# Audio-tower megakernel on eight cores: each tile of the first three LayerNorms in a PSUM bank of its own, squares taken per tile, and four changes to the second chunk

## The chip, the cores and the metric

One Trainium2 chip, eight cores on two dies. Every core computes one of the eight sequences of the batch; the cores share nothing but weights that each loads for itself. The metric is device microseconds of the slowest core, the median of three runs. A core has TensorE (PE, matmul), VectorE (DVE), ScalarE (ACT), GpSimd (POOL) and SyncE (SP, which here only issues DMAs).

## The reference

For one sequence `x` of 750 tokens by 128 channels, three blocks follow each other:

```python
# 1: token block
h = silu(conv1d(x.T, w_compress))                # 128 -> 64
h = silu(conv1d(h, w_main, padding=1))           # 64 -> 64, three taps
h = conv1d(h, w_expand).T                        # 64 -> 128
y = layer_norm(h + x, g, b)                      # LayerNorm 1
y = layer_norm(gelu(y @ w_ff1.T) @ w_ff2.T + y)  # LayerNorm 2
h = max_pool(y, 3 tokens, stride 1)              # 748 tokens
# 2: causal linear attention, 8 heads of 16, with decay
n = _layernorm(h)                                # LayerNorm 3
q, k, v = elu(q)+1, elu(k)+1, v  of  n @ qkv_w.T
log_lambda = cumsum(log(0.9 + 0.1 * sigmoid(n @ decay_w.T)))
num = q_t . sum_{s<=t}(k_s v_s decay_s);  den = q_t . sum_{s<=t}(k_s decay_s)
h = h + rmsnorm((num / den) @ out_w.T)
# 3: experts, 2 groups of 4, top-2 inside the chosen group, and a shared one
f = _layernorm(h)                                # LayerNorm 4
h = h + shared_swiglu(f) + sum_e comb_e * (swiglu(f) @ expert_out[e].T)
```

## The kernel before

A core cuts its 748 output tokens in two chunks of three tiles of 128 tokens. The second chunk needs from the first the last pooled columns, the running sum of the log decays and the running state of the attention. Both chunks go through the same list of named steps, `STEPS` (`compress conv ln1 y ff1 ln2 z pool ln3 hn v qk ktm cum`, then `s0 ... t2` of the attention, `at out res f gate`, `h0` to `h3` of the hidden layers, `shared cnt e0` to `e5` of the experts). Each engine has a generator `steps(c)` for each chunk, and a string in `ORDERS` (lines 92 to 97) tells for each engine which chunk's generator goes next; `w` is a third generator for the splitting of weights into high and low parts. Between engines only semaphores order the work, and each engine runs its own queue strictly in order.

What stands around the change:

- **Fills.** `keep_busy(c, name)` (line 367) issues `FILLS[c][name]` matmuls on zeros, 128x256 in the fast fp32r form, into a bank that is free at that step (`FREE_BANK`). Their results are never read. They stand in PE's queue just before a step's real matmuls.
- **LayerNorm 1 to 3.** `residual` (line 402) puts the centred residual into PSUM by a matmul with `center`, `projected` (line 408) adds the projected branch; for LayerNorm 3 `bias("eps", 3)` (line 414) and line 480 do the two. The three tiles lie side by side in one bank, 130 columns each, and the last matmul of the three raises `pe_ln` once. ACT takes the square of each tile with its row sum (`square`, line 706), POOL the power -0.5 (line 327), DVE multiplies (`normalise`, line 926), PE turns the result (`to_cm`, line 391), and ACT or DVE copies it out (lines 743, 934, 941).
- **Log decays.** In `cum` PE adds up the logs of a chunk by matmuls (lines 525, 527); the second chunk first adds the three tiles of the first.
- **State.** `turn` (lines 572, 576, 580) multiplies the queries with the state of the tiles before. In the second chunk each of its three tiles does so with the last state of the first chunk (line 572) and with its own (line 576).
- **Routing.** `route` steps on DVE (lines 1068 to 1105) choose experts; ACT gives them one exponential (line 792), which needs another activation table than the SiLU of the hidden layers (line 799).

```python
def square(n, width):
    act.wait_ge(s["pe_ln"], n + 1)
    for j in range(TILES):
        last = A(junk[c][:, j, 0:width], bank(c, (2, 1, 3)[n], j * width, (j + 1) * width), ACT.Square,
                 scale=D ** -0.5, accum_out=var[c][:, j:j + 1])
    last.then_inc(s["var_ready"], 1)
```

## Time and profile before

| | us |
|---|---|
| median of 3 runs, slowest core | 103.97 (103.74 to 104.11) |
| the profiled execution's own time | 104.12 |
| its span, slowest core (core 6) | 102.3 |
| spans of the eight cores | 101.3 to 102.3 |
| PE busy in the span | 96.6 (94%), 688 matmul instructions |
| DVE, ACT, POOL busy | 62.4, 46.1, 35.9 |
| granted clock, mean of each core | 0.995 to 1.000 |

A timeline row gives the start of a run of equal instructions from the span's start, how long they take together, engine, line, operation, output and inputs, and their count; in brackets the idle time before them and what ended it. A matmul on fp32 operands is two instructions. Rows of PE overlap, since a matmul is counted until its last column has drained: what a row costs the queue is the start of the next row less its own start.

### The profile page before, as it was taken

Reading aid. Unit: us, or ns where it says so; the run is one execution under the profiler, and the core shown is the slowest. Engines: PE = TensorE matmul, PEld = TensorE weight load, DVE = VectorE, ACT = ScalarE, POOL = GpSimd, SP = SyncE. Lnnn points to the kernel's source line nnn. Section 1 sums busy time; section 2 is a strip of 40 time slices with the busy share of each in tenths; the row PEclk is TensorE's granted clock in tenths of the full one; section 3 lists DMA queues with packets and bytes.
Section 4 is the critical chain, followed back from the end, with each engine's and each line's share of the span. In section 5 each row is a group of like instructions: output and inputs, shape, how many; then the busy total and the mean of one; then the engine's idle time right before and its main releaser. Section 6 shows DMA issues by size and latency. Waiting matters only on the chain.

```text
span 102.3 us, 1894 instructions; the slowest of 8 cores (101.3 to 102.3 us)
## 1 busy us (share of the span) xinstructions
PE 96.6 (94%) x688; PEld 79.2 (77%) x688; DVE 62.4 (61%) x202; ACT 46.1 (45%) x137; POOL 35.9 (35%) x60
## 2 busy tenths in 40 slices
PE   4999999999999999999999989999999999999960
PEld 4944779889859656787548979999899889888850
DVE  4603268690379878686596944994664697408281
ACT  5033579138774343572311049255079656133600
POOL 4700301404970077003023030333303297407780
PEclk9999999999999999999999999999999999999999
DMA  2989920000000000000000000000000000000011
GB/s 18 276 196 263 317 91 6 0 0 0 0 6 6 0 0 0 0 0 6 0 0 0 0 6 0 0 0 0 0 3 0 6 3 26 26 0 0 0 51 48
DMA packets 1750, 3.47 MB, mean 34 GB/s; under 512 B 205, under 2 KB 1483, under 8 KB 1613
## 3 DMA queue, kind: packets, MB, share of 16 engines
q1 hardware_dynamic: 1597, 3.25, 11.9%
q10 hardware_dynamic: 144, 0.11, 0.4%
q8 instruction: 5, 0.08, 0.4%
q14 instruction: 4, 0.03, 0.1%
HBM read 2.97 MB, written 0.38 MB: 33 GB/s over the span
## 4 chain that ended last, share of the span: by engine, by line
PE 88%; DVE 6%; ACT 1%; issue 1%; DVEq 0%
PE PS L367 17%; PE PS L540 7%; PE PS L683 5%; PE PS L685 5%; PE PS L684 5%; PE PS L402 4%; PE PS L561 3%; PE PS L634 3%; PE PS L635 3%; PE PS L639 3%; PE PS L391 3%; PE PS L653 3%; PE PS L580 2%; PE PS L424 2%; PE PS L408 2%; PE PS L555 2%
## 5 line engine op out<-in xcount | busy, mean ns | idle before, releaser
L367 PE MATMUL PS<-busy 128*128 128x256 f32 x145 | 24.5, 307 | 1.5 <-DVE busy L839 1.5
L367 PEld LDWEIGHTS PS<-busy 128*128 128x128 f32 x145 | 20.5, 203 | 2.2 <-DVE busy L839 1.5
L327 POOL TENSOR_TENSOR rstd<-var,weights 128x3 f32<-128x3 f32 x6 | 5.2, 866 | 23.0 <-ACT squares L706 23.0
L318 POOL TENSOR_TENSOR w_lo<-split_staged,w_hi 128x384 fp32r<-128x384 f32 x8 | 8.1, 1022 | 6.3 <-DVE w_hi L914 6.3
L826 ACT ACTIVATE scores<-PS,comb 128x128 f32<-128x128 f32 x20 | 5.7, 368 | 9.2 <-PE PS L685 9.2
L683 PE MATMUL PS<-w_hi,h_hi 128*128 128x512 f32 (+1 forms) x26 | 9.9, 379 | 0.0
L684 PE MATMUL PS<-w_lo,h_hi 128*128 128x512 f32 (+1 forms) x26 | 9.8, 377 | 0.0
L685 PE MATMUL PS<-w_hi,h_lo 128*128 128x512 f32 (+1 forms) x26 | 9.8, 377 | 0.0
L993 DVE TENSOR_TENSOR scores<-PS,weights 128x512 f32<-128x512 f32 x12 | 7.7, 686 | 2.0 <-PE PS L540 1.9
L1119 DVE SCALAR_TENSOR_TENSOR held<-PS,comb,held 128x128 f32<-128x128 f32 x12 | 4.1, 345 | 7.0 <-PE PS L685 6.9
L540 PE MATMUL PS<-q_own,k 64*128 64x512 f32 x24 | 7.6, 641 | 0.0
L926 DVE TENSOR_TENSOR normed<-PS,rstd 128x384 f32<-128x384 f32 x6 | 3.3, 554 | 5.3 <-POOL rstd L327 5.3
L706 ACT ACTIVATE squares<-PS 128x130 f32<-128x130 f32 x18 | 4.8, 275 | 3.3 <-PE PS L480 3.0
L347 POOL TENSOR_TENSOR scores<-scores 128x256 f32<-128x256 f32 x5 | 3.7, 735 | 5.6 <-ACT scores L826 5.6
L685 PEld LDWEIGHTS PS<-w_hi,h_lo 128*128 128x128 f32 x26 | 4.9, 188 | 1.0
L684 PEld LDWEIGHTS PS<-w_lo,h_hi 128*128 128x128 f32 x26 | 4.9, 188 | 0.8
L683 PEld LDWEIGHTS PS<-w_hi,h_hi 128*128 128x128 f32 x26 | 4.9, 188 | 0.8
L634 PE MATMUL PS<-f_hi,w_hi 128*128 128x384 f32 x16 | 5.5, 342 | 0.0
L635 PE MATMUL PS<-f_hi,w_lo 128*128 128x384 f32 x16 | 5.4, 336 | 0.0
L774 ACT ACTIVATE num<-PS 128x256 f32<-128x256 f32 x6 | 2.3, 380 | 5.1 <-PE PS L561 5.1
L337 POOL TENSOR_TENSOR f_lo<-f,f_hi 128x384 fp32r<-128x384 f32 x2 | 2.0, 1002 | 7.1 <-DVE f_hi L1062 7.1
L341 POOL TENSOR_TENSOR h_lo<-q_exp,h_hi 128x384 fp32r<-128x384 f32 x2 | 2.0, 1008 | 6.4 <-ACT h_hi L802 6.4
(203 smaller groups left out, 225.3 us busy)
## 6 DMA issues: line engine op xcount, KB each, us to landing
split_staged<-wsplit SPq DMA_DIRECT2D x1, 1536.0 KB, 11.0
weights<-wpack SPq DMA_DIRECT2D x1, 705.0 KB, 7.9
out<-held SPq DMA_DIRECT2D x4, 64.0 KB
x<-x_cm SPq DMA_DIRECT2D x1, 192.5 KB, 3.4
x<-x_cm SPq DMA_DIRECT2D x1, 183.5 KB, 4.3
weights<-wpack SPq DMA_DIRECT2D x1, 161.0 KB, 3.3
weights<-wpack ACTq DMA_DIRECT2D x1, 104.0 KB, 3.6
out<-held SPq DMA_DIRECT2D x1, 63.0 KB
```

The costliest lines, as they stand in the source:

```text
L318: TT(w_lo[:, cols], staged[:, cols], w_hi[:, cols].bitcast(F32), ALU.subtract).then_inc(w_low, 1)
L327: TT(rstd[c][:, :], var[c][:, :], w("halfneg"), ALU.pow).then_inc(s["rstd_ready"], 1)
L367: mm(PS[:, CB * c + FREE_BANK[name], 0:BUSY], busy[:, 0:D], busy[:, :], start=True, stop=True)
L540: mm(PS[:, B + 2 + r, :].rearrange("p (a n) -> p a n", a=GH), k[c][rows, tile(j)], q_own[c][rows, :, tile(j)], start=True, stop=True, tile ...
L634: mm(dst, part(name, 0, lo, hi), f_hi[c][:, :], start=True, stop=False)
L635: mm(dst, part(name, 1, lo, hi), f_hi[c][:, :], start=False, stop=False)
L683: mm(dst, hi, part("expert_out", 0, *cols), start=hh == 0, stop=False)
L684: mm(dst, hi, part("expert_out", 1, *cols), start=False, stop=False)
L685: last = mm(dst, lo, part("expert_out", 0, *cols), start=False, stop=hh == 1)
L706: last = A(junk[c][:, j, 0:width], bank(c, (2, 1, 3)[n], j * width, (j + 1) * width), ACT.Square, scale=D ** -0.5, accum_out=var[c][:, j:j ...
L826: last = A(prod[c][k % 2][:, e, :], bank(c, 1, e * D, (e + 1) * D), ACT.Identity, scale=comb[c][:, j, 1, e:e + 1])
L993: V.tensor_tensor(sm[c][j % 2][:, b, :, :], src, causal, ALU.mult).then_inc(s["masked"], 1)
```

## The change

It does six things.

- A chunk's four PSUM banks are dealt out anew: tile j of LayerNorms 1 to 3 lies in bank 1 + j, with bank 0 left for convolution, feed-forward and the turned result. Each tile's last matmul raises `pe_ln`, and each of ACT's three squares waits for its own tile. The one bias matmul of LayerNorm 3 (390 columns) becomes three of 130, and the turn of `h` moves from `ln3` behind it, into `hn`.
- The second chunk's `cum` adds one summed tile of the first chunk's logs, which POOL makes by two additions, in place of three tiles.
- The second chunk's states carry the first chunk's last state (one more addition on DVE), so that two of three matmuls on line 572 go.
- The second chunk's exponential and the routing steps behind it move from before the hidden layers to behind them; one table load goes.
- `ORDERS` is a new set of strings for all four engines.
- `FILLS` is a new table. Its `pool` entries, 10 and 21, have no call any more, since the call in `pool` is gone; 109 fills are issued where there were 145.

```diff
 ORDERS = dict(
-    PE="00w101010010100100010100100010110001010100111110010011001101000111101101110110111",
+    PE="00w101010011001010110010001000010001010011110010100111001110000101111101111010111",
...
 FILLS = [
-    dict(compress=14, y=9, ln2=3, z=3, pool=2, ln3=2, hn=14, v=3, ktm=6, cum=2, s0=1, f=24, gate=4, h0=1, cnt=3, e0=1),
-    dict(y=18, ln2=1, pool=5, cum=1, out=4, f=11, gate=6, h0=1, e5=6),
+    dict(compress=13, conv=1, y=1, ff1=10, pool=10, ln3=5, hn=11, ktm=3, cum=5, at=2, out=4, f=2, gate=1, cnt=2, e0=8, e1=5),
+    dict(conv=3, ff1=7, z=3, pool=21, ln3=3, hn=2, cum=2, s0=2, out=4, f=2, h1=2, e5=6),
 ]
...
+                    if name == "ktm" and c == 0:
+                        pool.wait_ge(s["log_ready"], 1)
...
+                        TT(logl_sum[:, :], logl[0][:, 0, :], logl[0][:, 1, :], ALU.add).then_inc(logl_summed, 1)
...
                 def projected(src, name):
                     lo, hi = WCOLS[name]
                     for j in range(TILES):
-                        last = mm(PS[:, B + b, j * NC1:(j + 1) * NC1], src[:, tile(j)], W[0:HALF + 1, lo:hi],
-                                  start=False, stop=j == TILES - 1, skip_group_check=True)
-                    last.then_inc(s["pe_ln"], 1)
+                        mm(PS[:, B + 1 + j, 0:NC1], src[:, tile(j)], W[0:HALF + 1, lo:hi], start=False,
+                           stop=True).then_inc(s["pe_ln"], 1)
...
-                keep_busy(c, "pool")
-                pe.wait_ge(b_split, 8)
-                bias("eps", 3)
                 yield "pool"
                 keep_busy(c, "ln3")
+                pe.wait_ge(b_split, 8)
+                for j in range(TILES):
+                    mm(PS[:, B + 1 + j, 0:NC1], ones2[:, :], brow_r[:, BROW["eps"][0]:BROW["eps"][0] + NC1], start=True,
+                       stop=False)
...
-                to_tm(h[c], 0, "pe_htm")
                 yield "ln3"
                 keep_busy(c, "hn")
+                to_tm(h[c], 0, "pe_htm")
...
                 if c:
-                    pe.wait_ge(S["log_ready"][0], 1)
-                earlier = [(0, j, 0) for j in range(TILES)] if c else []
+                    pe.wait_ge(logl_summed, 2)
+                    mm(place, w("ones"), logl_sum[:, :].unsqueeze(1).broadcast_to([D, TILES, HEADS]), start=True,
+                       stop=False, skip_group_check=True)
...
-                    if c:
-                        pe.wait_ge(S["state_ready"][0], state_steps(TILES - 1))
+                    if c and j == 0:
+                        pe.wait_ge(S["state_ready"][0], state_steps(0, TILES - 1))
                         mm(place, q[c][:, tile(j)], state[TILES - 1][:, :], start=first, stop=False, skip_group_check=True)
...
                 def square(n, width):
-                    act.wait_ge(s["pe_ln"], n + 1)
                     for j in range(TILES):
-                        last = A(junk[c][:, j, 0:width], bank(c, (2, 1, 3)[n], j * width, (j + 1) * width), ACT.Square,
+                        act.wait_ge(s["pe_ln"], TILES * n + j + 1)
+                        last = A(junk[c][:, j, 0:width], bank(c, 1 + j, 0, width), ACT.Square,
                                  scale=D ** -0.5, accum_out=var[c][:, j:j + 1])
                     last.then_inc(s["var_ready"], 1)
...
-                    src = tiled(bank(c, (2, 1, 3)[n], 0, TILES * width))[:, :, 0:D]
+                    src = PS[:, CB * c + 1:CB * c + 1 + TILES, 0:D]
...
-                        if j:
-                            dve.wait_ge(s["state_ready"], state_steps(j) - 1)
+                        if c and j == 0:
+                            dve.wait_ge(S["state_ready"][0], state_steps(0, TILES - 1))
+                        if c or j:
+                            dve.wait_ge(s["state_ready"], state_steps(c, j) - 1)
                             V.tensor_tensor(now, now, state[c * TILES + j - 1][:, :], ALU.add).then_inc(s["state_ready"], 1)
...
+                if c == 0:
+                    exponentials()
+                    nc.scalar.preload_act_table_set("silu_and_others")
                 yield "gate"
...
+                if c:
+                    exponentials()
                 yield "shared"
```

How the order moves is seen at three places. Line numbers of the changed kernel are nine to thirty-four higher; L376 is its fill, L400 its turn to channels, L411 the residual, L417 the projected branch, L469 the feed-forward's first matmul.

ACT from the first conv output to the second feed-forward, before:

```order
L719 ACTIVATE conv_out<-PS,weights 64x192 x2
L715 ACTIVATE conv_in<-PS,weights 128x366
L706 ACTIVATE squares,var<-PS 128x130 x3
L719 ACTIVATE conv_out<-PS,weights 64x192
L719 ACTIVATE conv_out<-PS,weights 64x174
L722 ACT_TABLE_LOAD
L729 ACTIVATE ff_hidden<-PS,weights 64x192 x2
L706 ACTIVATE squares,var<-PS 128x130 x6
```

and of the change:

```order
L728 ACTIVATE conv_out<-PS,weights 64x192 x2
L715 ACTIVATE squares,var<-PS 128x130 x3
L724 ACTIVATE conv_in<-PS,weights 128x366
L728 ACTIVATE conv_out<-PS,weights 64x192
L728 ACTIVATE conv_out<-PS,weights 64x174
L731 ACT_TABLE_LOAD
L715 ACTIVATE squares,var<-PS 128x130 x3
L738 ACTIVATE ff_hidden<-PS,weights 64x192 x2
```

The first chunk's squares of LayerNorm 1 now stand ahead of the second chunk's conv input, and the second chunk's squares ahead of the first chunk's GELU (`ff_hidden`).

PE from the turn of the first chunk's LayerNorm 3 to its values, before:

```order
L367 MATMUL PS<-busy 128x256 x14
L391 MATMUL PS<-weights,normed 128x128 x3
L367 MATMUL PS<-busy 128x256 x3
L414 MATMUL PS<-brow_r,ones 128x408
L497 MATMUL PS<-weights,n_0 128x136 x3
```

and of the change:

```order
L376 MATMUL PS<-busy 128x256 x11
L405 MATMUL PS<-weights,h 128x128 x3
L400 MATMUL PS<-weights,normed 128x128 x3
L376 MATMUL PS<-busy 128x256 x3
L488 MATMUL PS<-brow_r,ones 128x130 x3
L492 MATMUL PS<-weights,h 128x130 x3
L422 MATMUL PS<-brow_r,ones 128x408
L508 MATMUL PS<-weights,n_0 128x136 x3
```

The second chunk's LayerNorm 3 (L488, L492) now stands ahead of the first chunk's values (L508); before it stood behind the first chunk's scores.

PE from the first chunk's output projection to its LayerNorm 4 (`f_normed`), before:

```order
L600 MATMUL PS<-weights,at_cm 128x128 x3
L540 MATMUL PS<-q_own,k 128x512 x2
L555 MATMUL PS<-vd,k_tm 128x136
L561 MATMUL PS<-scores,vd 32x128 x8
L540 MATMUL PS<-q_own,k 128x512 x2
L555 MATMUL PS<-vd,k_tm 128x136
L561 MATMUL PS<-scores,vd 32x128 x8
L572 MATMUL PS<-state,q 128x136
L580 MATMUL PS<-weights,num 128x68 x2
L367 MATMUL PS<-busy 128x256 x24
L391 MATMUL PS<-weights,f_normed 128x128 x3
```

and of the change:

```order
L609 MATMUL PS<-weights,at_cm 128x128 x3
L376 MATMUL PS<-busy 128x256 x2
L549 MATMUL PS<-q_own,k 128x512 x4
L564 MATMUL PS<-vd,k_tm 128x136
L570 MATMUL PS<-scores,vd 32x128 x8
L549 MATMUL PS<-q_own,k 128x512 x2
L376 MATMUL PS<-busy 128x256 x2
L400 MATMUL PS<-weights,f_normed 128x128 x3
```

All of the second chunk's scores (L549) now stand behind the first chunk's output projection, one of its attention steps (L564, L570) and its first turn go behind `f_normed`, and 2 fills stand where 24 stood.

## Rows read from the trace of the kernel before

**Rows 1.** The page, its first part: busy time of the engines.

```profile
PE 96.6 (94%) x688; PEld 79.2 (77%) x688; DVE 62.4 (61%) x202; ACT 46.1 (45%) x137; POOL 35.9 (35%) x60
```

**Rows 2.** The page, the chain that ended last, by engine and by line.

```profile
PE 88%; DVE 6%; ACT 1%; issue 1%; DVEq 0%
PE PS L367 17%; PE PS L540 7%; PE PS L683 5%; PE PS L685 5%; PE PS L684 5%; PE PS L402 4%; PE PS L561 3%; PE PS L634 3%; PE PS L635 3%; PE PS L639 3%; PE PS L391 3%; PE PS L653 3%; PE PS L580 2%; PE PS L424 2%; PE PS L408 2%; PE PS L555 2%
```

**Rows 3.** The page, the costliest group: the fills.

```profile
L367 PE MATMUL PS<-busy 128*128 128x256 f32 x145 | 24.5, 307 | 1.5 <-DVE busy L839 1.5
```

**Rows 4.** Timeline of PE: the first fills, a long run later, its next row.

```profile
1.52 3.36 PE L367 MATMUL PS<-busy 128*128 128x256 f32 x14 [1.52 <-DVE busy L839]
...
17.05 2.39 PE L367 MATMUL PS<-busy 128*128 128x256 f32 x18
19.28 0.49 PE L391 MATMUL PS<-weights,normed 128*128 128x128 f32 x3
```

**Rows 5.** Timeline of PE: prices of matmuls that change.

```profile
22.02 0.34 PE L414 MATMUL PS<-brow_r,ones 128*128 128x390 f32 x1
...
46.15 0.79 PE L527 MATMUL PS<-logl,weights 128*128 128x24 f32 x6
46.79 0.38 PE L525 MATMUL PS<-logl,weights 128*128 128x24 f32 x2
...
63.13 0.39 PE L572 MATMUL PS<-state,q 128*128 128x136 f32 x2
63.36 0.39 PE L576 MATMUL PS<-state,q 128*128 128x136 f32 x2
...
70.90 0.44 PE L660 MATMUL PS<-bexp_r,counts_cm 128*128 128x128 f32 x3
```

**Rows 6.** Timeline of PE and of ACT: LayerNorm 1 of the first chunk.

```profile
9.94 0.94 PE L408 MATMUL PS<-weights,conv_out 65*128 65x130 f32 x6
...
10.92 0.28 ACT L706 ACTIVATE squares<-PS 128x130 f32<-128x130 f32 x1 [0.29 <-PE PS L408]
...
11.44 0.28 ACT L706 ACTIVATE squares<-PS 128x130 f32<-128x130 f32 x1
...
13.60 0.49 PE L391 MATMUL PS<-weights,normed 128*128 128x128 f32 x3
```

**Rows 7.** Timeline of ACT: table load, GELU of the first chunk, squares.

```profile
13.39 1.28 ACT L722 ACT_TABLE_LOAD   x1
15.45 0.84 ACT L729 ACTIVATE ff_hidden<-PS,weights 64x192 f32<-64x192 f32 x2 [0.78 <-PE PS L458]
16.32 0.28 ACT L706 ACTIVATE squares<-PS 128x130 f32<-128x130 f32 x1
...
17.33 0.28 ACT L706 ACTIVATE squares<-PS 128x130 f32<-128x130 f32 x1
```

**Rows 8.** Timeline of PE: first scores, then the second chunk's LayerNorm 3.

```profile
33.23 1.13 PE L540 MATMUL PS<-q_own,k 64*128 64x512 f32 x4
34.29 0.94 PE L480 MATMUL PS<-weights,h 128*128 128x130 f32 x6
```

**Rows 9.** Timeline of DVE and of PE: LayerNorm 4 of the first chunk.

```profile
53.31 0.87 DVE L1031 SCALAR_TENSOR_TENSOR held<-o_scaled,rrms,held 128x128 f32<-128x128 f32 x3
...
56.15 0.86 DVE L1047 TENSOR_SCALAR f_normed<-held,f_mv,f_rstd 128x128 f32<-128x128 f32 x3 [0.96 <-POOL f_rstd L334]
...
58.23 0.49 PE L391 MATMUL PS<-weights,f_normed 128*128 128x128 f32 x3
```

**Rows 10.** Timeline of PE: first expert unit; the second chunk's shared expert.

```profile
71.36 0.40 PE L683 MATMUL PS<-w_hi,h_hi 128*128 128x512 f32 x1
...
84.58 0.54 PE L649 MATMUL PS<-weights,counts 128*128 128x128 f32 x3
```

**Rows 11.** Timeline of PE: matmuls that each raise a semaphore, one that doesn't.

```profile
61.74 0.51 PE L639 MATMUL PS<-f_lo,w_hi 128*128 128x384 f32 x2
62.08 0.34 PE L634 MATMUL PS<-f_hi,w_hi 128*128 128x384 f32 x1
```

More of the change, by code:

```diff
@@ L459, in steps @@
                 last.then_inc(s["pe_ff1"], 1)
-                residual(y[c], 0, 1)
+                residual(y[c], 0)
                 yield "ff1"
@@ L518, in steps @@
                 if c:
-                    pe.wait_ge(S["log_ready"][0], 1)
-                earlier = [(0, j, 0) for j in range(TILES)] if c else []
-                earlier += [(c, j, j + 1) for j in range(TILES - 1)]
-                for n, (of, j, first) in enumerate(earlier):
-                    if (of, j) == (c, 0):
-                        pe.wait_ge(s["log_ready"], 1)
-                        mm(place, w("tri"), logl[c][:, :, :], start=n == 0, stop=False, skip_group_check=True)
-                    rows = rows_of(of, j)
-                    last = mm(place[:, first:TILES, :], w("ones", p1=rows),
-                              logl[of][0:rows, j, :].unsqueeze(1).broadcast_to([rows, TILES - first, HEADS]),
-                              start=(of, j) == (0, 0) and c == 1, stop=(of, j) == (c, TILES - 2), skip_group_check=True)
+                    pe.wait_ge(logl_summed, 2)
+                    mm(place, w("ones"), logl_sum[:, :].unsqueeze(1).broadcast_to([D, TILES, HEADS]), start=True,
+                       stop=False, skip_group_check=True)
+                pe.wait_ge(s["log_ready"], 1)
+                mm(place, w("tri"), logl[c][:, :, :], start=c == 0, stop=False, skip_group_check=True)
+                for j in range(TILES - 1):
+                    last = mm(place[:, j + 1:TILES, :], w("ones"),
+                              logl[c][:, j, :].unsqueeze(1).broadcast_to([TILE, TILES - 1 - j, HEADS]),
+                              start=False, stop=j == TILES - 2, skip_group_check=True)
                 last.then_inc(s["pe_cum"], 1)
@@ L718, in steps @@
                 for p, a, b in token_halves(n_front):
-                    last = A(h2[c][0:HALF, a:b], PS[p:p + HALF, CB * c + 1, 0:b - a], ACT.Silu, bias=vec("main", p, p + HALF))
+                    last = A(h2[c][0:HALF, a:b], PS[p:p + HALF, CB * c, 0:b - a], ACT.Silu, bias=vec("main", p, p + HALF))
                 last.then_inc(s["h2_ready"], 1)
@@ L736, in steps @@
                 square(2, NC1)
-                act.wait_ge(s["pe_htm"], 1)
-                A(held[c][:, :, :], tiled(bank(c, 0, 0, WIDE)), ACT.Identity).then_inc(s["held_ready"], 1)
                 if c == 0:
@@ L741, in steps @@
                 yield "ln3"
+                act.wait_ge(s["pe_htm"], 1)
+                A(held[c][:, :, :], tiled(bank(c, 0, 0, WIDE)), ACT.Identity).then_inc(s["held_ready"], 1)
                 act.wait_ge(s["pe_y"], 3)
```

92 lines of the change are left out of this document (56 added, 36 removed).

## The prediction

> **What bounds the kernel now.** I read the page first. PE is busy for 94% of the span, the other engines for 35 to 61% [rows 1], and the chain that ended last lies on PE for 88% of the span [rows 2]. That looks like a kernel bound by matmul work, but the heaviest line of that chain, 17% of the span, is the fills, whose results nobody reads [rows 2, 3]. So a second reading was needed: what does a fill cover, and is the next real matmul ready when the last fill is issued? The timeline prices a fill: 18 of them from 17.05 to 19.28, 0.124 us each [rows 4]. 145 of them are 18 us of PE's queue. Where a fill covers a wait it costs nothing; where it runs past the wait, it is the bound. The clearest place is LayerNorm 4 of the first chunk: DVE is through with the normalised tiles at 57.01, and PE turns them at 58.23, because 24 fills stand ahead [rows 9]. 1.2 us are lost there to fills alone. In front, up to the first scores at 33.23 [rows 8], the bound is the chain of chunk 0 through its LayerNorms: matmuls, squares on ACT, power on POOL, product on DVE, turn on PE, copy. PE's real work fits in that chain's gaps. Behind it real matmuls fill most of PE's time.
>
> The profiled execution took 104.12 us with a span of 102.3 us, so 1.8 us lie outside the span; the median of the runs is 103.97, 0.15 below it. The sum is made against 104.12 and then moved by that 0.15.
>
> **PE's work, priced.** Each number is a start less the start before it, or a difference of two rows.
>
> - Fills: 109 are issued for 145. 36 x 0.124 = -4.5 us [rows 4].
> - Second chunk's `cum`: three broadcast matmuls took 0.64 us [rows 5]; two of them go: -0.43.
> - Second chunk's `turn`: a product with the first chunk's state is 0.23 us [rows 5]; two go: -0.46. The DVE addition in their place lies beside other work.
> - LayerNorm 3's bias: one fast matmul of 390 columns lasts 0.34 us, three of 128 columns last 0.44 [rows 5]: +0.10 per chunk, +0.20.
>
> Together PE's queue gets 5.2 us shorter. If nothing new waited, that would be the gain. Fills that go leave the waits they covered, so I walked PE's new queue forward through the rows and asked at each real matmul what it waits for. POOL's two additions for the log sum are small, no row has such a one, and they lie between pieces of the weight split more than 10 us ahead of their reader: 0, with 1 us on either side changing nothing.
>
> **Stretch 1, to the first scores (33.23): +0.25 us.** 16 fills go (-2.0), the second chunk's LayerNorm 3 comes in from behind (+1.3, [rows 8] show 0.94 of it), bias +0.2, so work -0.5; new waits +0.75. Step by step:
>
> - The squares. Before, the first begins at 10.92, when all three tiles are there, and the third at 11.44 [rows 6]. PE delivers a tile every 0.26 us, ACT squares one every 0.26. With a bank and a signal per tile, two of three squares lie beside PE's matmuls: 0.45 us off the chain, and the turn at 13.60 [rows 6] moves to about 13.15. The normalisation over three banks has the same elements; I cost it at nothing.
> - The GELU is late. ACT now has behind the second chunk's conv its table load (1.28) and that chunk's squares (16.32 to 17.33, 1.0) before the first chunk's GELU [rows 7]. The second conv ends near 13.0, its copy at 13.9, the load at 15.2, the squares at 16.1; PE's 10 fills end at about 15.8, so the feed-forward matmul is done at 16.35 and the GELU starts at 16.4 instead of 15.45 [rows 7]: 0.95 late.
> - Half comes back at once. Before, the first chunk's squares of LayerNorm 2 stood behind the second's and began only at 17.33 [rows 7]. That queue is gone: 0.4 late after LayerNorm 2. LayerNorm 3 gains another 0.5 by tiles: 0.1 early.
> - Then the second chunk's bias and LayerNorm 3 stand ahead of the first chunk's values: 0.75 late. Seven fills and a bias behind the turn of k become five fills: 0.25 late at the first scores.
>
> **Stretch 2, to the first expert unit (71.36, [rows 10]): -1.5 us.** Work: 11 fills -1.4, the moved LayerNorm 3 -1.3, `cum` and `turn` -0.9: -3.6. New waits +2.1. PE runs ahead, and the first chunk's output projection comes 1.8 us earlier. But then DVE has the scaling, the first chunk's residual and statistics (from 53.31 to 0.96 ahead of 56.15 before, 1.9, [rows 9]) and the second chunk's masks in one queue, and PE stands for about 1.7 us before the second chunk's second scores and 1.1 us before its third. LayerNorm 4's turn then comes at 55.8 instead of 58.23 [rows 9]: -2.4, the 1.2 of overrun included. By the second chunk's `at` it is -2.0, and 10 fills where 4 stood before the experts give back 0.8.
>
> **Stretch 3, to the second chunk's shared expert (84.58, [rows 10]): -0.6 us.** 9 fills fewer, -1.1; waits +0.5, of which 0.3 before the second chunk's last hidden layer, whose SiLU stands on ACT behind four expert products. The exponential that moved has its table load behind the SiLUs; it ends about 3 us before the experts' sums need it. **Stretch 4** is the same work behind the same six fills: 0.
>
> Sum: 0.25 - 1.5 - 0.6 = -1.85, taken as -1.8. 104.12 - 1.8 = 102.3, against the median 102.2.
>
> **A rule against the change.** Two matmuls that each raise a semaphore start 0.17 us apart, the step of their neighbours that raise none: 61.74 to 62.08 for two [rows 11]. The change raises 12 signals more, and by these rows they cost nothing. The Trainium skill (TensorE: Matmul & The Clock Gate, "The cost: per-tile semaphore tail") says that each increment costs about 26 ns in a tail, one behind the other. By it 12 more would be an estimated 0.3 us. The row speaks for no cost where matmuls of 0.17 us follow each other; it is a rival below.
>
> **Rivals.** A measurement of this kernel tells 0.3% (0.3 us) from no change.
>
> - *Waits don't come back in full* (0.14). My walk puts each new wait at its full length after the latest release I could find. If a third of the 3.3 us falls away: -2.9, 101.1. For it: 5.2 us of work really go. Against: DVE's queue at the second chunk's masks is plain.
> - *The front stays late* (0.18). The overlap by tiles gives less than 0.45 each, since ACT's waits between squares break its rhythm or the tiles don't come fast enough (the change would then not do what it says), and the GELU's 0.95 isn't made good. The 0.95 then stays for the whole chain: -0.7, 103.3; with the three overlaps of 0.5 lost too, +0.3 or so less the part hidden, 104.0. I give half of it to faster, half to no change.
> - *The clock falls* (0.10), the one that ends slower. The first 14 fills take 3.36 us, the 18 later ones 2.39 [rows 4]: 0.24 against 0.13 each, the two levels 1.2 and 2.4 GHz, before and after PE had been at work; the page's mean granted clock doesn't show that start. Of the 5.7 us in which PE is not busy [rows 1], 1.5 lie ahead of the first fill [rows 3] and most of the rest behind the last matmul, so no row tells what pauses of 1 to 2 us do. If the clock drops behind the pauses at the second chunk's scores (49.5 to 56) and stays low for 5 us (the first fills alone show 3.4), 4.5 us of matmuls cost twice: +4.5 less 1.2 that the waits there swallow, so -1.8 + 3.3 = +1.5, 105.5. It decides from 1.5 us of low clock on. Against it: a pause comes with real work before and after it.
> - *The signals cost what the rule says* (0.03): -1.8 + 0.3, 102.5 (worked out above from the rule's figure, an estimate), faster still.
> - *Forecast* (0.55): 102.2, its own range 101.4 to 103.2, from an error of 0.1 to 0.2 us at each of the six or seven waits that I placed.
>
> **How the numbers follow.** Faster: 0.55 + 0.14 + 0.03 + 0.09 = 0.81. Same: 0.08. Slower: 0.10 and the worst of the late front, 0.11. The range from 101.0 to 103.8 leaves out the fallen clock and the ends of the first two rivals, under 2 in 10.
>
> **What would show it.** Right: 109 fills; squares of tile 0 starting while PE is still at the projection of LayerNorm 1; the first chunk's GELU near 16.4; the first scores within 0.5 us of 33.2; the first chunk's turn of LayerNorm 4 near 55.8 with PE idle of 1 us or more before the second chunk's scores, released by DVE; the second chunk's shared expert near 82.7; PE's busy time some 5 us less and the span 1.8 us less. Wrong: fills that take 0.21 us each in the middle of the trace (the clock), first scores past 34.2 (the front), or waits in the scores of under 1 us together (more gain). The prediction fails if the pauses that the fills covered are longer than the work that went.

## The result, and the profile after

The changed kernel takes 102.35 us against 103.97, medians of four runs each: a ratio of 0.983 [0.9807, 0.9854]. 102.2 was predicted. Three of its four runs took 102.03 to 102.45 us; the fourth took 107.31, with one core 5 us behind the others, and here and below such runs count in the medians and not in the ratios. The profiled execution took 102.45 us with a span of 100.7, 1.68 less than before. Its slowest core is core 3; the rows of before are core 6's.

From the page of the changed kernel: busy time of the engines, the chain that ended last by engine, the fills, the wait at the scores.

```profile
PE 93.6 (93%) x648; PEld 75.2 (75%) x648; DVE 63.7 (63%) x203; ACT 44.7 (44%) x136; POOL 37.5 (37%) x62
...
PE 80%; DVE 9%; ACT 5%; issue 2%; POOL 1%; DVEq 0%
...
L376 PE MATMUL PS<-busy 128*128 128x256 f32 x109 | 20.8, 319 | 1.5 <-DVE busy L854 1.5
...
L549 PE MATMUL PS<-q_own,k 64*128 64x512 f32 x24 | 8.2, 639 | 1.3 <-DVE scores L1008 1.3
```

PE is busy for 3.0 us less [rows 1], and its share of the chain that ended last went from 88 to 80% in favour of DVE and ACT [rows 2]: PE now waits for them at places where it didn't. 109 fills are left of 145 [rows 3].

LayerNorm 1 of the first chunk on the changed kernel's timeline (start, duration, engine, operation):

```profile
10.21 0.94 PE L417 MATMUL PS<-weights,conv_out 65*128 65x130 f32 x6
...
10.74 0.28 ACT L715 ACTIVATE squares<-PS 128x130 f32<-128x130 f32 x1 [1.02 <-PE PS L417]
...
11.39 0.27 ACT L715 ACTIVATE squares<-PS 128x130 f32<-128x130 f32 x1
...
13.42 0.54 PE L400 MATMUL PS<-weights,normed 128*128 128x128 f32 x3
```

The first square begins 0.53 us behind the projection's first matmul, while PE is still at it; before, it was 0.98 [rows 6]. The third begins 1.18 behind it instead of 1.50. A reader who compares absolute times is misled here: cores begin the conv at different times (between 6.5 and 7.8 us), and from there cores at full clock run the same, to 0.03 us at the first scores and 0.08 at the end. So from here on I measure from the first conv matmul, 7.54 in the trace of before and 7.81 after.

| from the first conv matmul, us | before | after | change within this stretch | forecast |
|---|---|---|---|---|
| first scores | 25.69 | 26.67 | +0.98 | +0.25 |
| first expert unit | 63.82 | 63.08 | -1.72 | -1.5 |
| second chunk's shared expert | 77.04 | 75.51 | -0.79 | -0.6 |
| start of the last matmul | 91.02 | 89.36 | -0.13 | 0 |

The conv itself started 0.27 later on this core, and what follows the last matmul's start is 0.29 shorter. Front of the changed kernel, PE and ACT and DVE together:

```profile
14.17 1.28 ACT L731 ACT_TABLE_LOAD   x1
15.47 0.28 ACT L715 ACTIVATE squares<-PS 128x130 f32<-128x130 f32 x1
...
16.92 0.85 ACT L738 ACTIVATE ff_hidden<-PS,weights 64x192 f32<-64x192 f32 x2 [0.44 <-PE PS L469]
...
18.00 0.56 DVE L941 TENSOR_TENSOR normed<-PS,rstd 128x384 f32<-128x384 f32 x1 [0.48 <-POOL rstd L328]
...
18.61 0.55 PE L400 MATMUL PS<-weights,normed 128*128 128x128 f32 x3
...
18.91 1.07 PE L376 MATMUL PS<-busy 128*128 128x256 f32 x7
...
19.20 0.68 DVE L949 TENSOR_SCALAR y<-PS,weights 128x384 f32<-128x384 f32 x1 [0.38 <-PE PS L400]
...
19.93 0.55 PE L469 MATMUL PS<-y,weights 128*64 128x192 f32 x4
...
20.33 0.56 DVE L941 TENSOR_TENSOR normed<-PS,rstd 128x384 f32<-128x384 f32 x1 [0.45 <-POOL rstd L328]
20.40 0.94 PE L411 MATMUL PS<-weights,y 128*128 128x130 f32 x6
...
21.18 0.49 PE L400 MATMUL PS<-weights,normed 128*128 128x128 f32 x3
```

The GELU of the first chunk comes at 16.92, or 16.65 with the conv's 0.27 taken off (16.4 was forecast). But look at the end: the first chunk's normalised tiles, begun at 20.33, are turned at 21.18, when PE is through with the second chunk's feed-forward matmuls (19.93) and residual (20.40), which wait for the second chunk's y (19.20 to 19.88). That is a second chain beside the one I followed.

The pause at the second chunk's scores, PE and DVE of the changed kernel:

```profile
49.59 1.13 PE L549 MATMUL PS<-q_own,k 64*128 64x512 f32 x4
51.68 1.63 PE L549 MATMUL PS<-q_own,k 64*128 64x512 f32 x4 [0.96 <-DVE scores L1008]
...
54.67 1.63 PE L549 MATMUL PS<-q_own,k 64*128 64x512 f32 x4 [0.35 <-DVE scores L1008]
...
56.57 0.49 PE L400 MATMUL PS<-weights,f_normed 128*128 128x128 f32 x3
```

```profile
50.38 0.56 DVE L1041 TENSOR_TENSOR o_scaled<-PS,weights 128x384 f32<-128x384 f32 x1 [1.23 <-ACT squares L791]
50.85 1.28 DVE L1008 TENSOR_TENSOR scores<-PS,weights 128x512 f32<-128x512 f32 x2
52.05 0.87 DVE L1048 SCALAR_TENSOR_TENSOR held<-o_scaled,rrms,held 128x128 f32<-128x128 f32 x3
...
53.84 1.28 DVE L1008 TENSOR_TENSOR scores<-PS,weights 128x512 f32<-128x512 f32 x2
55.03 0.85 DVE L1064 TENSOR_SCALAR f_normed<-held,f_mv,f_rstd 128x128 f32<-128x128 f32 x3
```

PE stands where it was said to, released by DVE's masks (L1008). The turn is 1.93 us earlier against the conv than before (50.69 to 48.76); of the absolute time [rows 9], 58.23 to 56.57.

### The profile page after: what moved, and what is told of

It is laid out like the page before. It is cut to its first block, busy times and chain, and to the rows that moved or that the text cites. A ratio compares the mean times of both kernels' runs of the same rounds, so it can differ in the third digit from the quotient of the medians.

```text
span 100.7 us, 1817 instructions; the slowest of 8 cores (99.3 to 100.7 us)
## 1 busy us (share of the span) xinstructions
PE 93.6 (93%) x648; PEld 75.2 (75%) x648; DVE 63.7 (63%) x203; ACT 44.7 (44%) x136; POOL 37.5 (37%) x62
## 4 chain that ended last, share of the span: by engine, by line
PE 80%; DVE 9%; ACT 5%; issue 2%; POOL 1%; DVEq 0%
PE PS L376 13%; PE PS L549 5%; PE PS L692 5%; PE PS L694 5%; PE PS L693 5%; PE PS L570 3%; PE PS L662 3%; PE PS L400 3%; PE PS L643 3%; PE PS L517 3%; PE PS L589 2%; PE PS L417 2%; PE PS L432 2%; PE PS L644 2%; PE PS L411 2%; PE PS L648 2%
## 5 line engine op out<-in xcount | busy, mean ns | idle before, releaser
L376 PE MATMUL PS<-busy 128*128 128x256 f32 x109 | 20.8, 319 | 1.5 <-DVE busy L854 1.5
L376 PEld LDWEIGHTS PS<-busy 128*128 128x128 f32 x109 | 16.3, 207 | 4.5 <-issue 2.4
L328 POOL TENSOR_TENSOR rstd<-var,weights 128x3 f32<-128x3 f32 x6 | 6.1, 1018 | 14.2 <-ACT squares L715 14.2
L549 PE MATMUL PS<-q_own,k 64*128 64x512 f32 x24 | 8.2, 639 | 1.3 <-DVE scores L1008 1.3
L1008 DVE TENSOR_TENSOR scores<-PS,weights 128x512 f32<-128x512 f32 x12 | 7.6, 679 | 0.8 <-PE PS L549 0.8
L340 POOL TENSOR_TENSOR rrms<-ss,weights 128x3 f32<-128x3 f32 x2 | 1.7, 852 | 11.2 <-ACT squares L791 11.2
L549 PEld LDWEIGHTS PS<-q_own,k 64*128 64x128 f32 x24 | 2.7, 184 | 3.4 <-issue 2.6
```

What stands on the lines that cost most here:

```text
L328: TT(rstd[c][:, :], var[c][:, :], w("halfneg"), ALU.pow).then_inc(s["rstd_ready"], 1)
L376: mm(PS[:, CB * c + FREE_BANK[name], 0:BUSY], busy[:, 0:D], busy[:, :], start=True, stop=True)
L549: mm(PS[:, B + 2 + r, :].rearrange("p (a n) -> p a n", a=GH), k[c][rows, tile(j)], q_own[c][rows, :, tile(j)], start=True, stop=True, tile ...
L1008: V.tensor_tensor(sm[c][j % 2][:, b, :, :], src, causal, ALU.mult).then_inc(s["masked"], 1)
```

## The experiments

All kernels compute the whole reference. The first table gives landmarks from the first conv matmul, read from each kernel's trace, on a core whose clock stayed at 2.4 GHz unless noted. They repeat from core to core to less than 0.1 us, so they tell effects that the times cannot. Each row has the median time and the ratio to the kernel before, run beside it.

| kernel | first scores | out projection | LN4 turn, chunk 0 | first expert unit | last matmul's end | time, ratio to before |
|---|---|---|---|---|---|---|
| before | 25.69 | 41.72 | 50.69 | 63.82 | 91.29 | 103.97 |
| after | 26.67 | 40.67 | 48.76 | 63.08 | 89.63 | 102.35, 0.983 |
| e1_last_tile | 27.80 | 41.79 | 49.87 | 64.19 | 90.73 | 103.51, 0.9932 [0.9906, 0.9958] |
| e2_gelu_first | 27.18 | 41.18 | 49.26 | 63.56 | 90.12 | 103.83, 0.9956 [0.9937, 0.9975] |
| e3_values_first | 27.74 | 41.72 | 49.80 | 64.10 | 90.64 | 104.05, 0.9948 [0.9919, 0.9978] |
| e4_no_fills (low clock in front) | 28.95 | 42.94 | 50.68 | 63.68 | 89.94 | 109.4, 1.0262 [1.0236, 1.0288] |
| e5_before_f14 | 25.69 | 41.73 | 49.54 | 62.73 | 90.21 | 103.01, 0.9895 [0.9878, 0.9911] |
| e6_cum_turn_undone | 26.70 | 41.11 | 49.19 | 63.95 | 90.49 | 103.25, 0.9931 [0.9918, 0.9943] |
| e7_masks_first (core 7, the one at full clock) | 26.68 | 40.68 | 49.97 | 64.34 | 90.90 | 107.66, 1.0352 [1.0336, 1.0368] |
| e8_front_fills (core 0, at full clock) | 26.67 | 40.65 | 48.39 | 61.39 | 87.62 | 105.45, 0.9773 [0.9717, 0.9828], see there |
| e9_no_late_fills | 26.68 | 40.67 | 48.75 | 61.70 | 87.98 | 101.28, 0.9729 [0.9714, 0.9744] |
| e10_old_order | 24.53 | 41.41 | 49.63 | 62.56 | 90.54 | 103.32, 0.9935 [0.9917, 0.9953] |
| e11_no_f_fills | 26.67 | 40.66 | 48.40 | 61.40 | 87.66 | 101.03, 0.9704 [0.9677, 0.9731] |
| e12_ff1_six | 26.68 | 40.68 | 48.41 | 61.42 | 87.65 | 101.11, 0.9703 [0.9668, 0.9738] |

**What the tiles are worth: e1_last_tile**

```diff
-  act.wait_ge(s["pe_ln"], TILES * n + j + 1)
+  act.wait_ge(s["pe_ln"], TILES * (n + 1))
```

> The changed kernel, but each square waits for the third tile's matmul; the banks stay. Theory (per-tile squares are worth what the prediction put on them, 0.45 us per LayerNorm of the first chunk): the third square of the first chunk starts 0.4 to 0.5 us later behind its matmuls in each of the three LayerNorms, the first scores come 1.0 to 1.3 us later against the first conv matmul (26.67 us in the changed kernel), and the kernel takes 0.6 to 1.3 us more than the changed one, about 103.2. Rival (late front: the overlap is mostly lost because ACT's rhythm or other work ends later): the first scores move by less than 0.4 us, and the time stays within 0.3 us of 102.35.

The third square of LayerNorm 1 went back from 3.58 to 4.03 and the turn from 5.61 to 6.06, the first scores came 1.13 later, the end 1.10 later. At its place the overlap is worth the 0.45 forecast, and it stays in the kernel to its end. But the three together give 1.13 and not 1.4: the first chunk's turns are 0.45, 0.65 and 1.01 later behind LayerNorms 1, 2 and 3, since in the changed kernel other work on PE already ends last ahead of the second and the third: the first chunk's product ends 0.29 and 0.30 us before its turn there, and 0.05 and 0.06 here.

The edit also shows that the signals cost nothing: here the first square starts 0.98 us behind the projection's first matmul with three signals raised, in the kernel before 0.98 with one [rows 6].

**Which chain holds the front: e2_gelu_first, e12_ff1_six, e3_values_first**

```diff
 e2: PE and ACT orders: chunk 0 ff1 moved ahead of chunk 1 ln1, and
-  ... y=1, ff1=10, ...
+  ... y=1, ff1=8, ...
```

> The changed kernel with the first chunk's feed-forward matmul and its GELU ahead of the second chunk's expand and squares on PE and ACT, as before the change, and 8 fills for 10 ahead of it. Theory (the late GELU is what made the front late by 1.0 us): the GELU starts at once behind its table load, 7.7 us after the first conv matmul instead of 9.1; half of that is lost behind the second chunk's squares, and the first scores come 0.5 to 0.9 us earlier. Rival (the front is held by what stands later: the move of the transposes of h and of the second chunk's LayerNorm 3): the GELU is 1.2 us or more earlier, the first scores by less than 0.3.

The GELU moved 1.44 us earlier, and the first scores came 0.51 *later*: neither theory. The second chunk's squares of LayerNorm 1 now stood behind that GELU, its normalised tiles came 0.51 later (10.70 for 10.19), and everything behind moved by just that. On cores 0, 4, 6 and 7 the clock fell as well: core 0's first scores came at 28.71, its granted clock was 0.50 from 20 to 22 us, behind a stretch from 16 to 18 with PE busy for 0.77 us of 2. The time is set by those cores, so it isn't the order's price alone.

```diff
 e12: on top of e11 below
-  ... ff1=10, ...
+  ... ff1=6, ...
```

> The same with 6 fills for 10 ahead of the first chunk's feed-forward matmul, where in the changed kernel ACT is through with the second chunk's squares at 16.48 and the GELU starts at 16.92. Theory (the front's chain runs through this GELU, and 0.44 us are lost to fills there): the feed-forward matmul comes 0.45 us earlier (8.05 for 8.52 against the first conv matmul), the first scores 0.3 to 0.45 us earlier (26.67 in the changed kernel), and the kernel takes 100.5. Rival (the first scores hang on the second chunk's chain up to its h, which this GELU doesn't set): the feed-forward matmul is early, the first scores move by less than 0.15 us, and the kernel takes the same as the one without these edits.

The rival holds. The feed-forward matmul came at 8.04 for 8.52, the first chunk's normalised tiles of LayerNorm 2 at 12.03 for 12.52, and their turn at the same 13.37 as before the edit, because PE had the second chunk's residual ahead of it. The timeline of PE and DVE in this kernel (core 3, first conv matmul at 7.67) shows that the 0.49 us gained at the product are lost again ahead of the turn:

```profile
19.70 0.56 DVE L941 TENSOR_TENSOR normed<-PS,rstd 128x384 f32<-128x384 f32 x1
...
20.27 0.94 PE L411 MATMUL PS<-weights,y 128*128 128x130 f32 x6
...
21.04 0.49 PE L400 MATMUL PS<-weights,normed 128*128 128x128 f32 x3
21.57 0.68 DVE L956 TENSOR_SCALAR z<-PS,weights 128x384 f32<-128x384 f32 x1 [0.72 <-PE PS L400]
```

So the front hangs on the second chunk: table load, its squares, its y, its feed-forward matmuls and residual, then the first chunk's turn.

```diff
 e3: PE and ACT orders: chunk 1 ln3 moved behind chunk 0 v
```

> The changed kernel with the second chunk's LayerNorm 3 (bias, matmuls, squares) behind the first chunk's values on PE and ACT instead of ahead of them. Theory (the prediction's 0.75 for this step is real and on the chain): the values come 0.6 to 1.0 us earlier, the work stands then between the values and q and k, where the chain to the first scores runs as well, so that the first scores move by less than 0.3 us. Rival (values bind the scores by another way): the first scores come 0.5 us or more earlier. End of the kernel: within 0.3 us of 102.35 by the first, 0.4 or more below by the second.

The values came 0.74 earlier (20.28 for 21.02): the prediction's 0.75 for this step. But the first scores came 1.06 later, as neither said, and the end 1.01 later. ACT and DVE of this kernel (core 0, first conv matmul at 7.80):

```profile
31.32 0.58 ACT L763 ACTIVATE q_exp<-PS,minus 128x384 f32<-128x384 f32 x1 [0.44 <-PE PS L517]
...
31.84 0.56 DVE L941 TENSOR_TENSOR normed<-PS,rstd 128x384 f32<-128x384 f32 x1 [1.60 <-POOL rstd L328]
...
32.32 0.54 DVE L981 SCALAR_TENSOR_TENSOR q<-q_exp,PS 128x384 f32<-128x384 f32 x1
```

The exponential for q waits for PE, where the second chunk's LayerNorm 3 now stands ahead of the q matmuls: it is 0.72 later than in the changed kernel (23.52 for 22.80). Then q itself, on DVE, is 1.1 later (24.52 for 23.41), since DVE stands 1.60 us for POOL and then multiplies the second chunk's tiles first. I had reckoned with PE alone; two engines' queues hold the scores up.

**Tiles or order: e10_old_order**

```diff
 e10: on the changed kernel, the four ORDERS strings of the kernel before, and
+ dict(compress=14, y=5, z=3, ln3=2, hn=9, v=3, ktm=6, cum=2, s0=1, f=14, gate=4, h0=1, cnt=3, e0=1),
+ dict(y=14, ln3=5, cum=1, out=4, f=11, gate=6, h0=1, e5=6),
```

> The changed code (a bank and a signal per tile, cum and turn with the first chunk summed) with the kernel before's order on all four engines and its fills, less those for which the new banks leave no room or no wait (5 for 9 and 14 for 18 in LayerNorms 1 and 2, 9 for 14 in LayerNorm 3, 14 for 24 ahead of LayerNorm 4's turn). It tells the tiles from the new order. Theory (tiles gain 0.45 us a LayerNorm, and it is the new order that makes the front late by 2.1 us): the first scores come 0.9 to 1.4 us earlier than before (25.69 against the first conv matmul), at 24.3 to 24.8, where the changed kernel has 26.67; the kernel takes 101.0 to 101.8, less than the changed one. Rival (tiles gain only with the new order, since in the old one another wait ends last): first scores at 25.4 or later, and 102.0 to 102.7 from the fills, cum and turn alone.

In front the theory holds: 24.53, 1.16 ahead of before and 2.14 ahead of the changed kernel. The new order and its fills make the front late, not the tiles. But the time did not follow, 103.32 and not 101.0 to 101.8. By the out projection only 0.31 of the 1.16 is left, although `cum` is 0.44 shorter here too: five fills that stood ahead of the first scores now stand behind them (0.69), and PE waits 0.35 for the first chunk's attention result. At the end it is 0.75.

The comparison with e5 below says more. e5 is the kernel before with ten fills fewer at the same place, and nothing else changed. Against it e10 has a front 1.16 earlier, and yet its LayerNorm 4 turn comes 0.09 later and its end 0.33 later. So with the order of before (and these fills) all the other code changes together, tiles, `cum`, `turn` and routing, gain nothing in the end. What takes the gain back, beyond the two items above, was not tested.

**The fills' overrun: e5_before_f14**

```diff
 e5: on the kernel before
-  ... cum=2, s0=1, f=24, ...
+  ... cum=2, s0=1, f=14, ...
```

> The kernel before, with 14 fills for 24 ahead of the first chunk's turn of LayerNorm 4. Theory (1.2 us are lost there to fills alone): that turn comes 1.1 to 1.2 us earlier against the first conv matmul (50.69 in the kernel before), all of it reaches the first expert unit, and the kernel takes 0.8 to 1.2 us less, about 103.0 against 103.97. Rival (PE then stands at the next wait, since DVE or ACT is late there too): the turn comes earlier, the first expert unit by less than 0.4 us.

1.15 earlier at the turn, 1.09 at the expert unit, 1.08 at the end, 0.9 in the time. Ten instructions that compute nothing, taken from one place of the kernel before, give 1.05% [0.89, 1.22], three fifths of what the whole change gives.

**cum and turn: e6_cum_turn_undone**

```diff
 e6: in turn
-  if c and j == 0:
+  if c:
       pe.wait_ge(S["state_ready"][0], ...)
       mm(place, q[c][:, tile(j)], state[TILES - 1][:, :], ...)
```

and likewise cum's three broadcast products for one.

> The changed kernel with the second chunk's cum and turn as before: three broadcast products over the first chunk's tiles for one, no log sum on POOL, a product with the first chunk's state in each of three turns, one addition fewer on DVE. Theory (0.43 + 0.46 us of PE's work, priced by the rows, lie where PE is the bound): the first expert unit comes 0.7 to 0.9 us later against the first conv matmul than 63.06, and the kernel takes 0.7 to 0.9 us more than 102.35. Rival (the new waits at the second chunk's scores swallow the cum part, the waits behind the turns the other): 0.1 to 0.4 us.

0.44 later at the out projection, 0.87 at the expert unit, 0.86 at the end. Both prices were right, 0.43 and 0.46, and both lie on the path.

**DVE's queue and the clock: e7_masks_first**

```diff
 e7: DVE order: chunk 1 s1 moved ahead of chunk 0 res
```

> The changed kernel with the second chunk's second masks ahead of the first chunk's residual and statistics on DVE. Theory (DVE's queue is what PE stands for before the second chunk's third scores): that wait of PE, 0.5 us before and 0.5 us at the scores, goes, the first chunk's turn of LayerNorm 4 comes 0.8 to 1.2 us later than 48.75, and the first expert unit moves by less than 0.5 us either way, since the queue only changes its order. Rival (the first chunk's residual alone is the critical chain): the first expert unit comes as much later as the turn, 0.8 us or more.

On core 7, whose clock stayed high, the turn came 1.21 later and the expert unit 1.26 later: the rival holds, the first chunk's residual is the critical chain. PE's wait before the third scores went, and one of 2 us ahead of the turn took its place. On the other cores the clock fell behind it, core 6 among them:

```profile
55.32 0.51 PE L376 MATMUL PS<-busy 128*128 128x256 f32 x2
57.79 0.55 PE L400 MATMUL PS<-weights,f_normed 128*128 128x128 f32 x3 [1.96 <-DVE f_normed L1064]
...
62.68 0.52 PE L644 MATMUL PS<-f_hi,w_lo 128*128 128x384 f32 x1
63.00 0.52 PE L643 MATMUL PS<-f_hi,w_hi 128*128 128x384 f32 x1
```

These matmuls of 384 columns follow each other at 0.32 us; in the changed kernel it is 0.175. The kernel is 5% slower than the changed one. The order alone accounts for some 1.3 us of it (core 7); the rest is the low clock, since in every run the cores with a mean clock of 0.997 or more had a span of 100.5 to 100.7 us and the others one of 104.3 or more.

**Which fills hold the clock: e4_no_fills, e8_front_fills, e9_no_late_fills, e11_no_f_fills**

```diff
 e4:
-FILLS = [dict(compress=13, conv=1, y=1, ff1=10, ...), dict(conv=3, ff1=7, ...)]
+FILLS = [dict(compress=13), dict()]
```

> The changed kernel with none of its 96 fills but the first 13. Theory (pauses of 1 to 2 us between real work do not lower the clock; fills in waits are free and only those that run past a wait cost): granted clock stays above 0.98 and matmuls of 384 columns stay at 0.17 us, the 13 us of fills go mostly into idle time, and the kernel gains 0.3 to 1.2 us, about 101.6. Rival (the fills hold the clock): 384-column matmuls take 0.32 us or more in some stretch, and the kernel gets slower by 2 us or more, 104.5 or above.

The rival holds: every core fell somewhere, and no run was under 106.7 us. Windows of core 3 in front (stretch, length, busy time and count of PE, PEld, DVE, ACT, POOL, granted clock, DMA share, GB/s):

```profile
12.00:14.00 2.00, 1.52 (x12) 0.91 (x11) 1.23 (x4) 1.32 (x3) 0.10 (x1) 1.00 0.50 197
14.00:16.00 2.00, 2.00 (x13) 1.44 (x13) 1.97 (x6) 1.98 (x8) 0.11 (x1) 0.68 0.00 0
16.00:20.00 4.00, 3.23 (x15) 2.66 (x16) 2.72 (x6) 1.69 (x8) 2.55 (x3) 0.50 0.02 4
20.00:25.00 5.00, 4.88 (x23) 4.18 (x20) 2.56 (x5) 2.00 (x8) 1.95 (x3) 0.50 0.00 0
```

The clock went from full to half before 15 us, behind a stretch with PE busy for three quarters, and stayed there to 28. Behind the first scores it was full, and from there this core needs 34.73 us from the first scores to the expert unit, where the changed kernel needs 36.41: the fills there cost it 1.7 us. So the next three kernels take them away in part:

```diff
 e8: no fills behind the first scores (42 fewer)
-  ... cum=5, at=2, out=4, f=2, gate=1, cnt=2, e0=8, e1=5),
-  ... hn=2, cum=2, s0=2, out=4, f=2, h1=2, e5=6),
+  ... cum=5),
+  ... hn=2),
 e9: none behind chunk 0's LayerNorm 4 turn (30 fewer than the changed kernel)
+  ... cum=5, at=2, out=4, f=2),
+  ... hn=2, cum=2, s0=2),
 e11: as e9, without chunk 0's f=2 (32 fewer)
```

> The changed kernel with its fills up to the first scores and none behind them. In the kernel with no fills the clock of core 3 stayed at full speed behind the first scores, and from there to the first expert unit it took 34.73 us, where the changed kernel takes 36.39. Theory (38 fills less in stretches 2 to 4, 4.6 us of queue; those that run past a wait are worth 1.5 to 2 us): cores with full clock end 1.5 to 2.0 us earlier, about 87.8 against 89.60 from the first conv matmul. The clock theory, with this fill table's fills as what holds it: on some cores it falls to 0.5 behind the pauses at the second chunk's scores, as cores 0, 4 and 5 of the kernel with no fills showed from 55 us on, and since the slowest core counts, the kernel takes 103 us or more. Rival to that (the clock falls only where the front had let it fall before): no core shows it, and the kernel takes 100.5 to 101.

(42 fills are gone, not the 38 in that text.) Six runs gave 100.9, 102.31 and four between 105.42 and 105.78, in which one to three cores had a mean clock of 0.934. Cores of one execution part: some behave as the clock theory says, some as its rival. Core 1, then core 0, which agree up to the out projection (40.65 both), core 0 running 0.87 us behind in absolute time; of core 1 first the pause on PE and the same four matmuls once more behind it:

```profile
50.36 1.63 PE L549 MATMUL PS<-q_own,k 64*128 64x512 f32 x4 [1.20 <-DVE scores L1008]
...
53.34 2.58 PE L549 MATMUL PS<-q_own,k 64*128 64x512 f32 x4
...
50.00:52.00 2.00, 1.64 (x5) 0.68 (x5) 2.00 (x8) 0.00 (x0) 0.00 (x0) 1.00 0.03 8
52.00:54.00 2.00, 2.00 (x20) 1.43 (x21) 1.97 (x9) 0.38 (x1) 0.85 (x1) 0.62 0.00 0
54.00:56.00 2.00, 2.00 (x5) 0.50 (x4) 1.57 (x6) 0.00 (x0) 0.00 (x0) 0.50 0.00 0
56.00:60.00 4.00, 4.00 (x29) 3.33 (x30) 1.29 (x4) 1.06 (x2) 1.00 (x1) 0.50 0.00 0
```

```profile
50.00:52.00 2.00, 0.80 (x5) 0.56 (x4) 2.00 (x5) 0.00 (x0) 0.82 (x1) 1.00 0.00 0
52.00:54.00 2.00, 1.86 (x21) 0.70 (x19) 1.97 (x11) 0.07 (x1) 0.45 (x1) 1.00 0.04 8
54.00:56.00 2.00, 1.79 (x6) 0.82 (x7) 1.90 (x8) 0.31 (x1) 0.40 (x1) 1.00 0.00 0
```

Core 1 fell between 52 and 53 us, behind the pause at the second chunk's scores, was low until about 66, and ended 5.6 us behind core 0 (93.19 against 87.62 from the conv). This is the rival "the clock falls" in the place that the prediction named for it. Not every core fell there: core 5 had a granted clock of 0.64 from 48 to 50 us, ahead of that pause and behind PE's wait of 0.40 us at the out projection. The Trainium skill (TensorE: Matmul & The Clock Gate, "HAM oscillation — how this bites in real kernels") tells of a kernel in which waits for DMA between pieces of matmul work let the clock drop, so that each next piece starts at half speed. Core 1's rows show the same behind a wait for DVE, a granted clock of 0.62 and then 0.50; core 0's, with the same wait, don't.

> The changed kernel with its fills up to the first chunk's turn of LayerNorm 4, and none behind that turn. In the kernel with front fills alone, cores whose clock stayed at 2.4 GHz took 13.0 us from that turn to the first expert unit, against 14.3 in the changed kernel, and the clock fell, where it fell, from 52 us on, ahead of that turn. Theory (the 8 fills around the second chunk's cum, at, out and first scores and the 2 ahead of the turn are what keeps the clock up there; the later ones only run past waits): no core falls below 0.99, the turn stays at 48.7 against the first conv matmul, the first expert unit comes at 61.7, the end at 88.0 for 89.60, and the kernel takes 100.8 (100.5 to 101.2). Rival (the later fills hold the clock too): some core shows a fall behind 58 us, and the kernel takes 103 or more.

The landmarks are as expected to 0.05 us: 48.75, 61.70, 87.98, and no core is below 0.992 in any of four runs. With the ten fills around the second chunk's `cum`, `at`, `out` and first scores back, and the two ahead of the turn, the clock holds; the 30 later ones were pure cost, 1.65 us. The time is 101.28, a little above the range expected, and 2.7% below the kernel before.

> The kernel without late fills, with the two fills ahead of the first chunk's turn of LayerNorm 4 gone as well. They stand behind the pauses at the second chunk's scores; in the kernel with front fills alone, cores with full clock had that turn at 48.4 for 48.75, and where the clock fell, it fell ahead of the place of these two. Theory: no core falls below 0.99, the turn comes 0.35 us earlier, the first expert unit at 61.4 and the end at 87.6 against the first conv matmul, the kernel takes 100.9. Rival (they are part of what holds the clock): some cores fall between 50 and 58 us, and the kernel takes 102 or more.

As expected again: the turn at 48.40, the end at 87.66, the clock at 0.993 or more in all six runs, 101.03 us. e11 has the ten fills that e8 lacks and is otherwise the same: of the fills behind the first scores only these ten are needed, as a group; how many of the ten was not tried. e8 ran on another chip than e11. e5 and e6, on e8's chip, kept a mean clock of 0.998 or more in every run, so that chip does not lower the clock by itself, but e8 and e11 were not run on one chip. e11 is the best version found; e12 can't be told from it.

## Why the prediction was right, and where it wasn't

- **Squares by tile, -0.45 each:** the mechanism was right, and the first is right in size (e1: third square and turn 0.45 later without it). The three together gave 1.13 where 1.4 was forecast (e1). Against the kernel before, the 0.45 at the first turn (5.61 for 6.06) is partly luck. The third square is only 0.32 earlier there (3.58 for 3.90), since in the new order the first two squares start 0.40 us apart, not 0.27; in these traces that is so wherever the squares follow a SiLU or a GELU (e1, which undoes the overlap only, shows the 0.40 too). The rest comes from the fills ahead of the turn: before, nine of them ran past the normalised tile, which ended at 5.87.
- **The late front, +0.25:** the step that failed. It was +0.98, and the first scores at 34.48 us lie past the 34.2 that the prediction had named as a sign of being wrong. "Half comes back at once: 0.4 late after LayerNorm 2, LayerNorm 3 0.1 early" followed the GELU on ACT (which came 1.20 late, not 0.95). The first chunk's turn of LayerNorm 2 came 0.95 late (13.37 for 12.42), not 0.4, since on PE the second chunk's feed-forward matmuls and residual stand ahead of it, and these hang on the second chunk's table load and squares; e12 shows it (a GELU 0.48 earlier moves nothing), and e2 from the other side. The +0.75 of the second chunk's LayerNorm 3 was right (e3, 0.74). Smaller: LayerNorm 3 gained 0.24 and not 0.5 (its turn is 0.71 late). The transposes of h now stand ahead of that turn (0.33, from 26.62 to 26.95 in the changed trace), a move that I did not price; its share was not tested.
- **The rival "the front stays late"** named the right place with a wrong reason. It put the time at 103.3 and up. The lateness is a loss in this order: where e1 and e3 make the front 1.13 and 1.06 later still, the end is 1.10 and 1.01 later. What made up for it lies behind the front. And an early front alone is no gain: with the order of before (and fills of its own) e10 has a front 2.14 us earlier and ends 0.91 later. Whether the new order would gain by an earlier front is open: e12 was to test it, and its front did not move.
- **Fills' overrun at LayerNorm 4, 1.2:** right; e5 shows 1.15 at the turn and 1.08 at the end.
- **cum and turn, -0.43 and -0.46:** right; e6 shows 0.44 and 0.43.
- **LayerNorm 4's turn, -2.4:** it is 1.93 earlier, 0.5 short of the forecast, and so is the first expert unit (0.74 earlier for 1.25): the front's lateness, carried on.
- **Waits at the second chunk's scores:** 1.7 and 1.1 us forecast, 2.8 in all. By starts, the four matmuls from 51.68 began 1.03 late and took 0.5 more than unhindered ones, those of 54.67 the same with 0.43 and 0.5: 2.5. Released by DVE, as said. Moving the masks up, which the row invites, is no cure (e7).
- **The expert unit, -1.5 in the stretch:** -1.72. **Stretch 3, -0.6:** -0.79. **Stretch 4, 0:** -0.13. These three errors, 0.54 together, made up for most of the 0.73 of the front. So the total (-1.66 for -1.85) is better than its parts, and that is luck.
- **The clock:** 10% was given for a fall behind the pauses, by the argument that real work stands on both sides. That argument is worth little: e8 has the same work around the pauses and fell. It lacks ten fills ahead of them, by which the pause is 1.20 us for 0.96, with PE waits of 0.20 and 0.40 us shortly before. The change stayed on the right side because of the fills that its table keeps there.
- **PE's busy time,** forecast some 5 us less, is 3.0 less. The fills alone went from 24.5 to 20.8, 3.7 and not 4.5. I had priced the queue by starts, while the page sums busy time with the modelled end of each last matmul ahead of a wait; that this is the whole difference is argued, not shown.
- **The signals:** no cost, as forecast. The first square that waits for all three tiles starts 0.98 us behind the first matmul, with three signals (e1) and with one [rows 6]. At 26 ns an increment, as the Trainium skill has it (TensorE: Matmul & The Clock Gate, "The cost: per-tile semaphore tail"), two more would be an estimated 0.05 us; these rows don't show it, with matmuls 0.11 us apart.
- **The routing move,** the fourth item of the change, has no run of its own.

What the change is made of, then, by the runs: tiles 1.10 (e1), cum and turn 0.86 (e6), the overrun at LayerNorm 4 about 1.08 (e5, measured in the kernel before), together 3.04, of which 1.66 arrive from conv to end. The difference is put down to the new order with its later front and new waits, and to fills of 1.65 us that cover nothing (e9); how it splits is not settled, and the kernel before also had fills of that sort. Nor do the parts add up in any order: e10 has tiles, `cum` and `turn` and ends 0.33 later than e5, which has none of them. On this evidence the code changes pay only together with an order and fills that can use them.

## What to carry to other kernels

Price filler work like any other: for each run of it, look whether the next real instruction was ready when the last filler was issued, and take away what runs past; but test it on every core's granted clock, since the filler ahead of a pause can be all that keeps the clock up. When two interleaved chains share an in-order engine, follow both to the instruction that joins them: an earlier finish on the one that you watch is worth nothing if the other's work stands ahead of it in a queue. Test code changes and a new order apart as well as together: here the first gained nothing without the second. And measure landmarks against an event behind the start-up noise; effects of 0.1 us then show in one execution.

## What the hardware showed that I had not expected

Cores with the same program and the same landmarks to 0.03 us part at a pause: in e8 cores 0, 2, 4 and 6 kept a mean clock of 0.995 to 1.0, cores 3 and 5 fell for a short time (the turn at 49.33 and 49.64 for 48.39) and cores 1 and 7 from about 53 to about 66 us. Once low, core 1's clock stayed low through 10 us in which the windows show PE busy without a break (from 54 to 64 us). One core of eight that falls sets the kernel's time, so a pause that four traces of eight show to be harmless is not harmless.
